# Earlier loads of x at two places and a finer last tile in an eight-core attention and feed-forward kernel

### Which function is being tuned?

```python
# per batch entry: x is 4096 x 1024, f32
q = softmax(x @ Wq, axis=-1)                 # over features
k = softmax(x @ Wk, axis=-2)                 # over the 4096 tokens
v = x @ Wv
ctx = k.T @ v * scale
y = layernorm(x + (q @ ctx / 1024) @ Wo + bo)
# feed-forward on y, with y_prev = y shifted by one token
xr = mu_r * y + (1 - mu_r) * y_prev
xk = mu_k * y + (1 - mu_k) * y_prev
out = sigmoid(xr @ W_r.T) * (relu(xk @ W_k.T) ** 2 @ W_v.T)
result = layernorm(y + out)
```

### What was edited?

1. On SyncE's queue, the load of x of window 0 is issued ahead of the four transposes of exp(q) of window 0 instead of after them; the loads of windows 1 and 2 stay behind the transposes.
2. VectorE's bias additions to window 0 move up by one step (`2 <= c < 6` in place of `3 <= c < 7`). Those to window 1 stay at steps 4 to 7.
3. GpSimd asks for x transposed of window 1, and x of window 0 behind it, when the third of the eight pieces of Wk has landed, in place of the sixth.
4. In the last window the statistics of each half tile follow at once on that half. Tiles 2 and 3 get their moments, their power and their scaling each by itself. The last tile is scaled by VectorE in two halves of 512 columns (subtract the mean, multiply by the factor), without `nmr`, and each half is stored by itself; before, ScalarE scaled both tiles in whole rows.

```diff
-        transpose_q(0)
         e.wait_ge(gsa, 4)
         e.wait_ge(gsv, 4)
         load_x(0)
+        transpose_q(0)
         load_x(1)
...
         store(NW - 1)
+        for h in range(2):
+            e.wait_ge(olast, h + 1)
+            e.dma_start(out=out_h[N - 128:N, 512 * h:512 * (h + 1)],
+                        in_=xw[(NW - 1) % 3][:, 3 * D + 512 * h:3 * D + 512 * (h + 1)]
+                        ).then_inc(sto[(NW - 1) % 3], 16)
...
-        e.wait_ge(l_wk[5], 16)
+        e.wait_ge(l_wk[2], 16)
         load_xt(1)
         load_xn(0)
...
+        def rstd2_last():
+
+            w = NW - 1
+            for t in (2, 3):
+                n = 2 * w + t
+                e.wait_ge(vv2, n)
+                e.tensor_tensor(rs2[w % 2][:, t:t + 1], ve2[w % 2][:, t:t + 1], mhalf[:, t:t + 1],
+                                ALU.pow).then_inc(gp2, 1)
+                if t == 2:
+                    e.wait_ge(gp2, n)
+                    e.tensor_tensor(nmr2[w % 2][:, t:t + 1], nm2[w % 2][:, t:t + 1],
+                                    rs2[w % 2][:, t:t + 1], ALU.mult).then_inc(pw2, 1)
...
         out_apply(NW - 1, 2)
-        out_apply(NW - 1, 3)
...
+        def last_apply():
+            w, t = NW - 1, NT - 1
+            e.wait_ge(gp2, 2 * w + 3)
+            for h in range(2):
+                xs = xw[w % 3][:, t * D + 512 * h:t * D + 512 * (h + 1)]
+                e.tensor_scalar(xs, xs, mv2[w % 2][:, 2 * t:2 * t + 1], rs2[w % 2][:, t:t + 1],
+                                ALU.subtract, ALU.mult).then_inc(olast, 1)
...
             m_evict(c)
-            if 3 <= c < 7:
-                add_bo(0, c - 3)
+            if 2 <= c < 6:
+                add_bo(0, c - 2)
             if c >= 4:
                 add_bo(1, c - 4)
...
                 for j in range(2, 8):
                     z_tile(w, j)
+                    z_bn(w, j)
                     if j % 2:
-                        z_stats(w, j // 2)
+                        z_aggr(w, j // 2)
+                last_apply()
                 continue
```

More of the change, by code:

```diff
@@ L194, in build_nc @@
     vb2 = sem("vb2"); va2 = sem("va2"); vv2 = sem("vv2"); gp2 = sem("gp2"); pw2 = sem("pw2"); oap = sem("oap")
+    olast = sem("olast")
     def xt_loaded(w):
@@ L219, in store @@
         def store(w):
-            for t in range(NT):
+            for t in range(NT if w < NW - 1 else NT - 1):
                 e.wait_ge(oap, NT * w + t + 1)
@@ L284, in sync_program @@
         store(NW - 1)
+        for h in range(2):
[3 more added lines that the diff above has]
+                        ).then_inc(sto[(NW - 1) % 3], 16)
         for i in range(3):
-            e.wait_ge(sto[i], 64 * len(range(i, NW, 3)))
+            last = 16 if i == (NW - 1) % 3 else 0
+            e.wait_ge(sto[i], 64 * len(range(i, NW, 3)) + last)
     def gpsimd_program(e):
@@ L361, in gpsimd_program @@
                 load_xq(w + 3)
-            rstd2(w, 1)
+            if w < NW - 1:
+                rstd2(w, 1)
+        rstd2_last()
     def tensor_program(e):
@@ L939, in z_tile, with z_bn, z_aggr @@
             e.scalar_tensor_tensor(xs, th[j % 4][:], 0.5, xs, ALU.mult, ALU.add).then_inc(zev, 1)
[L941 to L948, removed]
+        def z_bn(w, j):
+            if j == 0 and w >= 1:
+                e.wait_ge(va2, NT * w)
+            e.wait_ge(zev, 8 * w + j + 1)
+            e.bn_stats(bs2[:, 6 * j:6 * (j + 1)],
+                       xw[w % 3][:, j * 512:(j + 1) * 512]).then_inc(vb2, 1)
+        def z_aggr(w, t):
             if t == 0 and w >= 2:
@@ L952, in z_stats @@
             e.bn_aggr(mv2[w % 2][:, 2 * t:2 * t + 2], bs2[:, 12 * t:12 * t + 12]).then_inc(va2, 1)
-            if t % 2:
-                m, r = mv2[w % 2][:].rearrange("p (t s) -> p t s", s=2), slice(t - 1, t + 1)
+            single = w == NW - 1 and t >= 2
+            if t % 2 or single:
+                m, r = mv2[w % 2][:].rearrange("p (t s) -> p t s", s=2), slice(t if single else t - 1, t + 1)
                 e.wait_ge(va2, NT * w + t + 1)
@@ L957, in z_stats @@
                 e.tensor_scalar(ve2[w % 2][:, r], m[:, r, 1], EPS, None, ALU.add).then_inc(vv2, 1)
+        def z_stats(w, t):
+            z_bn(w, 2 * t)
+            z_bn(w, 2 * t + 1)
+            z_aggr(w, t)
+        def last_apply():
[5 more added lines that the diff above has]
+                                ALU.subtract, ALU.mult).then_inc(olast, 1)
         for i in range(8):
```

### What does the profiler show before the change?

One profiled execution on the slowest core, in us unless ns is written; L12 is line 12 of the kernel. 1 busy time (PEld: TensorE's weight loads), 2 busy tenths in 40 slices (PEclk: granted clock), 3 DMA queues, 4 the chain that ended last, 5 costly groups with the idle time before them and its releaser, 6 DMA issues.

```text
span 934.3 us, 13175 instructions; the slowest of 8 cores (923.3 to 934.3 us)
## 1 busy us (share of the span) xinstructions
PE 876.3 (94%) x4160; PEld 409.9 (44%) x4160; DVE 613.0 (66%) x1028; ACT 348.9 (37%) x773; POOL 57.3 (6%) x84
## 2 busy tenths in 40 slices
PE   5879999999999398899999999999999999989995
PEld 1324444444445143445445445445444444435442
DVE  1245676667783166677777767777768768776754
ACT  2523222222214002445516426335435444417443
POOL 0021101010200000000100100100100000000000
PEclk9989999999999799899999999999999999999998
DMA  8999999996699922300740550460280190112022
GB/s 240 321 176 159 171 152 139 130 124 86 80 171 170 245 94 36 56 1 1 109 162 1 78 192 1 62 209 1 37 234 1 27 217 29 22 24 90 1 91 90
DMA packets 117091, 98.91 MB, mean 106 GB/s; under 512 B 72864, under 2 KB 100512, under 8 KB 117024
## 3 DMA queue, kind: packets, MB, share of 16 engines
q1 hardware_dynamic: 85744, 65.56, 28.3%
q0 software_dynamic: 31280, 32.51, 25.0%
HBM read 97.00 MB, written 16.78 MB: 122 GB/s over the span
## 4 chain that ended last, share of the span: by engine, by line
PE 81%; DMA 6%; SPq 4%; DVE 4%; issue 3%; ACT 1%; POOL 1%; ACTq 0%; DVEq 0%; POOLq 0%
PE pd L544 12%; PE pd L401 12%; PE pd L510 12%; PE pd L489 11%; PE pd L385 11%; PE pd L574 10%; PE pd L563 10%; PE pd L526 3%; SPq L263 3%; DMA wk_f<-wk 2%; DMA wo_f<-wo 2%; DMA xt<-xT 1%; PE pd L456 1%; DVE xw L901 1%; DMA xw<-x 1%
## 5 line engine op out<-in xcount | busy, mean ns | idle before, releaser
L385 PE MATMUL pd<-xt,wk_sb 128*128 128x512 bf16 x512 | 122.1, 385 | 5.8 <-DMA xt<-xT 5.1
L510 PE MATMUL pd<-m_sb,qT 128*128 128x512 bf16 x512 | 117.1, 388 | 7.6 <-ACT qn L676 3.7
L563 PE MATMUL pd<-wr_sb,xr 128*128 128x512 bf16 x512 | 121.0, 379 | 0.0
L574 PE MATMUL pd<-wv_sb,ka 128*128 128x512 bf16 x512 | 120.9, 379 | 0.0
L401 PE MATMUL pd<-xn,kn 128*128 128x512 bf16 x512 | 119.0, 379 | 0.2 <-DVE g_acc L817 0.2
L489 PE MATMUL pd<-wq_sb,xq 128*128 128x512 bf16 x512 | 112.3, 379 | 1.0 <-DVE xw L872 1.0
L544 PE MATMUL pd<-xk,wk_sb 128*128 128x512 bf16 x512 | 112.0, 379 | 0.0
L629 ACT ACTIVATE kx<-pd,nm 128x512 bf16<-128x512 f32 x64 | 44.0, 687 | 147.1 <-DVE nm L803 137.6
L725 ACT ACTIVATE th<-pd 128x512 f32<-128x512 f32 x64 | 38.4, 600 | 131.5 <-PE pd L563 131.5
L817 DVE SCALAR_TENSOR_TENSOR g_acc<-g_acc,al,pd 128x512 f32<-128x512 f32 x112 | 82.4, 747 | 4.0 <-issue 0.8
L510 PEld LDWEIGHTS pd<-m_sb,qT 128*128 128x128 bf16 x512 | 50.7, 100 | 70.6 <-issue 14.9
(11 more groups left out here) (75 smaller groups left out, 880.6 us busy)
## 6 DMA issues: line engine op xcount, KB each, us to landing
xw<-x SPq DMA_DIRECT2D x32, 512.0 KB, 5.7
out<-xw SPq DMA_DIRECT2D x32, 512.0 KB, 4.1
xn<-x POOLq DMA_DIRECT2D x16, 512.0 KB, 12.3
xq<-xT POOLq DMA_DIRECT2D x8, 1024.0 KB, 10.7
xt<-xT POOLq DMA_DIRECT2D x7, 1024.0 KB, 13.9
wa_f<-wavT SPq DMA_DIRECT2D x16, 256.0 KB, 13.7
wo_f<-wo SPq DMA_DIRECT2D x8, 512.0 KB, 12.3
wk_f<-wk SPq DMA_DIRECT2D x8, 512.0 KB, 15.4
```

Of the source, the lines that this page charges most:

```text
L385: m = e.matmul(bank(s % 4), wk[:, c * D + 128 * i:c * D + 128 * (i + 1)], xt[w % 2][:, i * T:(i + 1) * T], start=(i == 0), stop=(i == 7))
L510: m = e.matmul(bank(2 + h), qT[:, d * T + 128 * t:d * T + 128 * (t + 1)], m_sb[:, d * D + 512 * h:d * D + 512 * (h + 1)], start=(d == 0), ...
L563: m = e.matmul(bank(4 + j % 2), xr[w % 2][:, k * T + 128 * t:k * T + 128 * (t + 1)], wr[:, k * D + 512 * h:k * D + 512 * (h + 1)], start=( ...
L574: m = e.matmul(bank(6 + j % 2), ka[:, k * T + 128 * t:k * T + 128 * (t + 1)], wv2[:, k * D + 512 * h:k * D + 512 * (h + 1)], start=(k == 0 ...
```

### What were the times without the change?

| | us |
|---|---|
| time, median of 3 runs | 932.85 (930.41 to 1015.08) |
| profiled execution, its own time | 935.82 |
| its span on the slowest core (core 3) | 934.3 |
| spans of the eight cores | 923.3 to 934.3 |
| TensorE matmul busy | 876.3 (94%) |
| VectorE busy | 613.0 (66%) |
| ScalarE busy | 348.9 (37%) |
| GpSimd busy | 57.3 (6%) |

### What was predicted before the run?

TensorE was taken to bound the kernel, so only its gaps and the tail could give time back: head 5, middle 2 and tail 2.5 sum to 9.5 us, from 932.85 to about 923.5 us, range 915 to 930.

### Faster or slower?

Run time went down by 0.57%.

The changed kernel takes 927.69 us (median of 7 runs, 924.8 to 928.38) against 932.85 before. The ratio is 0.9943, 95% interval [0.9923, 0.9962], a gain of about 5.3 us; 923.5 had been forecast. The highest time of before, 1015.08, is a disturbed run and is not in the ratio.

A forecast was written before the change was run, and what follows sets the result against it.

The forecast's parts named there:

- head: Start of the kernel, TensorE's wait for x' of window 1 and the slowed matmuls behind it: 5 us back.
- middle: Between the passes: the wait for x of window 0 goes, 2 us of the 15 come back.
- tail: End of the kernel: one statistic fewer at the end, two half scalings on VectorE, smaller last store: 2.5 us.
- a shift of the wait: Between the passes: 2 us of the 15 come back, the rest moves to another wait, with window 1's x.
- about 326: Between the passes: expected arrival in us of x of window 1, there at 328.50 before; then 338 instead of 340.05.
- 5 of the 7.7 us: Head: part counted as won of the wait for x' and slowed matmuls, since the next x' soon becomes the limit.
- A second limit: Head: the next x' soon becomes the limit, so only 5 of the 7.7 us are counted.
- The way to a slower kernel: Between the passes: transposes drain slowly, window 1's x near 340, middle loses 12 us, head and tail win 7; about 938.

### Why was the prediction right in its direction and too large in its size?

**The time.** Forecast were 923.5 us, within 2% and faster; 927.69 was measured, a gain of about 5 us where 9.5 were summed. It lies within the range of 915 to 930, and the direction held. The sum was head 5, middle 2, tail 2.5; on the mean of the eight cores of one profile of each kernel the head gave 4.1, the middle took 1.2, and the tail gave 2.7. Most of what is missing is the middle.

**The main cause.** The gain comes from head and tail. With the earlier load of x transposed of window 1 (x') alone the kernel took 928.88 us (0.9958 of before, interval 0.9934 to 0.9983), with the finer last tiles alone 929.03 (0.996, interval 0.9947 to 0.9973), and with the middle alone, the load of x of window 0 and its additions, 933.45 (1.0009, interval 0.9995 to 1.0022). The three add up to 6.8 us, the whole change gave 5.3 (interval 3.5 to 7.2). The largest gap the change aimed at, 15 us of TensorE idle between the passes, was not closed but handed on: x of window 0 is there in time, and VectorE then waits 16.09 us in its first bias addition to window 1. Behind that addition stands the copy of the last transpose of G, and TensorE waits 15.16 us for it, after 15.26 before. With the four additions to window 1 taken out of that loop, and the loads as in the changed kernel, the kernel took 909.5 us, 18 less than the changed one: the product with m_sb, the first of pass two, began at 317.89 instead of 334.56, and the granted clock was 1.00 in 300 to 340 us instead of 0.83, so it stayed at its upper level (2.4 GHz). With the additions left in the loop and the load of x of window 1 also put ahead of the transposes, the kernel took 918.41 us, and VectorE's wait fell to 5.72 us. So what holds TensorE there is an instruction on VectorE that waits for a late load ahead of the copy TensorE needs. Either end can be mended; the DMA queues do not hold TensorE by themselves.

The Trainium skill, "TensorE: Matmul & The Clock Gate", under "Step-by-step: what each phase is for", says that "PE is the *only* engine that reorders"; what TensorE pulls ahead there are its weight loads, its matmuls stay in order. The trace agrees for VectorE: a copy of 0.68 us whose data was ready near 309.7 ran at 327.40, behind the addition that waited.

**The middle was forecast as a shift of the wait, and its size was off.** That the wait would move to window 1's x was right, and so, nearly, was the way from there: 12.1 us were summed from its arrival to the product with m_sb, and 11.2 measured (323.39 to 334.56), after 11.6 before. What failed is the arrival. It was forecast 2.5 us sooner, "about 326" in place of 328.50. Counted from the first product of G, which takes the head's gain out, it came 249.1 us on after 249.8 before on the slowest cores, and on the mean of the cores 1.0 us later (247.5 after 246.5, and 247.5 also with the middle alone). Before, x of window 1 had been the next limit already, 5.0 to 6.0 us behind x of window 0 on every core, so taking away the first wait left it in place. Why it did not come sooner is argued, not shown: the transposes and the x of both windows have to be moved in either order, and the DMA share was 1.02 to 1.15 in both kernels up to there. On the slowest cores the stretch between the passes became 1.0 us shorter (261.3 to 260.3), on the mean of the cores 1.2 longer (257.8 to 259.0), and 1.6 longer with the middle alone. So the term was not -2 but about +1, a size that a pair of profiles hardly settles. The sum was read on the one core where x of window 0 came last, at 323.48; on the mean of the cores it was there at 319.1. VectorE's wait for x rose from 13.3 to 14.4 us on the mean of the cores (over the cores 9.0 to 16.7 before, 9.7 to 17.9 after).

**The head gave about 4 us, at or somewhat below its term.** Forecast were 5 of the 7.7 us that the wait for x' and the slowed matmuls behind it cost. On the slowest cores, asking 4.2 us sooner brought x' only 1.9 us sooner, since the load then took 16.4 us instead of 14.1 beside the last pieces of Wk. On the mean of the cores it was asked for 5.1 us sooner, and TensorE went on 2.6 us sooner: its wait fell from 4.4 to 2.4 us. The other 1.5 us of the 4.1 came from the matmuls behind the wait, and there from the clock: on the slowest cores it was granted at 0.77 in 60 to 75 us before and at 1.00 after, and the 48 matmuls took 10.52 us instead of 13.10. With the head alone the time fell by 3.9 us, interval 1.6 to 6.2, so the forecast of 5 is not excluded. The means over the eight cores bound it no better: 72.8 to 75.4 us to the first product of G in the five kernels that have the edit, 75.3 to 77.8 in the three that do not, 2.6 us between their means. A second limit, the next x', was named as the reason to count 5 and not 7.7, and did not appear: behind 63.90 TensorE runs on without a wait for a load.

The same page of the Trainium skill, "TensorE: Matmul & The Clock Gate", gives in "Wait — 56ns, not 53.3ns?" 215.7 ns from start to start for 512 columns at 2.4 GHz and 426.7 ns at 1.2. The trace agrees: 48 matmuls in 10.52 us, the last of 0.38, make (10.52 - 0.38) / 47 = 0.216 us each, and behind the gap between the passes, at a granted clock of 0.50 on core 4 of the changed kernel, 7 matmuls took 3.14 us and 10 took 4.42, which is 0.427 us for each more.

**The tail was right.** Forecast 2.5 us; from the end of the last matmul to the end of the span the mean of the cores is 7.5 us instead of 10.3, and 7.6 with the tail's edit alone (in the time of the whole kernel that edit gave 3.7 us, interval 2.5 to 4.9). Its parts came nearly as summed, here on the slowest cores. One statistic of 0.69 us stands at the end instead of two in 1.28, and from the start of the last addition to the start of the scaling it takes 2.9 us instead of 3.8. The scaling takes 1.00 us in two halves on VectorE, where ScalarE took 2.37 for two tiles. From the end of the scaling to the end of the span it takes 2.9 us instead of 3.2, so the smaller last store is worth about 0.3.

The Trainium skill, "Trainium Architecture — The Big Picture", under "The five engines, in one table", says that VectorE does simple arithmetic up to about three times as fast per element as ScalarE. Here the step was smaller: for one tile of 1024 columns in f32 ScalarE took 1.23 us (tile 2, which stayed there), VectorE 1.00 in two halves, and 0.81 in one piece in the first layer norm of the kernel before. Most of the 1.37 us won in the scaling is that the last tile no longer queues behind the third.

**The way to a slower kernel did not happen.** It had the transposes drain slowly behind the 2 MB put ahead of them, window 1's x near 340, and the middle lose 12 us. They did take longer on the queue, 31.39 us instead of 27.87, but x of window 1 was there at 323.39.

### What carries over to other kernels?

When a load comes too late for an engine that works in order, look at the next instruction on that engine that waits for a load, before moving the first load: if it also stands ahead of what the bottleneck needs, the wait is only handed on. Moving the waiting instruction behind the needed one was worth more here than moving loads. It gave 18 us on top of the change (909.5 us, 0.9749 of before), and with the additions to windows 0 and 1 both out of that loop and all loads between the passes in the order of before, the kernel took 915.14 us (0.9797 of before, where the change has 0.9943). Putting the load of x of window 0 ahead of the transposes gave nothing by itself (933.45 us); with that of window 1 there as well, the changed kernel took 918.41 us (0.9827). And size a term on all cores, not on the slowest, when arrivals of data set it.

### What did the runs show of the hardware that was not expected?

- The transposes of exp(q) were not held back by the whole load put ahead of them: they were on the queue 27.87 us with none ahead, 31.39 with 2 MB and 37.57 with 4 MB (slowest cores; 26.7, 30.1 and 36.2 on the mean). The DMA share stayed above 1 throughout: 1.12 in 282 to 305 us before, 1.05 and 1.15 in 278 to 301 and 301 to 323 us of the changed kernel.
- A gap of 15 us costs TensorE more than the gap. The 16 matmuls behind it took 5.29 us in the changed kernel, the 16 ahead of it 3.62 (at 309.56).
- Most of the spread of the cores is made where TensorE waits for data. In the changed kernel the stretch between the passes takes 253.7 to 263.2 us and the eight spans lie within 917.8 to 926.2; with the additions to window 1 out of the way it takes 243.3 on every core, and the spans lie within 903.6 to 906.5. The head and pass two keep a spread of their own: with the loads back in the order of before and the additions out of the loop, 72.0 to 77.4 us to the first product of G and spans of 905.2 to 913.4, though the stretch between the passes is again the same on all cores.
- The same head code reached the first product of G after 72.8 to 75.4 us on the mean of the cores in five profiles, so a term of 2 us in the head is not settled by one pair of profiles. The two highest, 75.3 and 75.4, are both from another chip than the two lowest; whether the chip is the cause is not shown.
